# Moving the last value tile into a free part of bank 5, the copy of Q ahead of the exponential, and the products of probabilities and values into one piece

### Which function is being tuned?

```python
for i in range(L):
    y = _attention(_norm(x), encoder_outputs, decoder_encoder_times_dist, enc_dec_attn_bias, ...)
    x = x + y
    y = jax.nn.relu(_norm(x) @ Wf1[i] + bf1[i]) @ Wf2[i] + bf2[i]
    x = x + y
...
def _attention(x, src, dist, bias, Wq, Wk, Wv, Wo, Wth, bth, Wto, bto):
    q = jnp.einsum('bfd,dnh->bfnh', x, Wq) * H ** (-0.5)
    k = jnp.einsum('btd,dnh->btnh', src, Wk)
    v = jnp.einsum('btd,dnh->btnh', src, Wv)
    hbias = jax.nn.relu(dist[..., None] @ Wth + bth)
    qs_bias = (hbias @ Wto + bto)[..., 0]
    logits = jnp.einsum('btnh,bfnh->bnft', k, q)
    logits = logits + bias + qs_bias[:, None]
    w = jax.nn.softmax(logits, axis=-1)
    out = jnp.einsum('bnft,btnh->bfnh', w, v)
    return jnp.einsum('bfnh,nhd->bfd', out, Wo)
```

### What was edited?

V3 leaves bank 6. It is made in columns 128 to 255 of bank 5, right behind group 3 of unit k = 0 (group 3 is one tile of 65 rows and fills only columns 0 to 127), and ScalarE copies it with that group. ScalarE copies Q ahead of the exponential of unit k = 0. The products of probabilities and values of units k = 1 and 3 are made in one piece of 13 tiles ahead of groups 0 and 1, where before 8 tiles stood ahead of these and 5 behind. The value tiles of bank 7 are made ahead of groups 2 and 3, where before they stood behind. The first pair has no group in its unit 0, so V3 is made there by itself; the counts of groups shift by one for that. The load of the next weights now waits for group 3 of unit k = 0 and for V2.

```diff
@@ -46,12 +46,12 @@
-FIRST = ("XN1", "XN2", "V3", "H0", "H1")
+FIRST = ("XN1", "XN2", "H0", "H1")
 BANK6 = {
-    "OPENING": (("Q",), ("V3",), (), ("PVa",)),
-    "MIDDLE": (("Q",), ("V3", "PVb"), ("O",), ("PVa",)),
-    "SIXTH": (("Q",), ("V3", "PVb"), ("XN1", "O"), ("PVa",)),
-    "SECOND": (("XN2", "Q"), ("V3", "PVb"), ("H0", "O"), ("H1", "PVa")),
+    "OPENING": (("Q",), (), (), ("PVa",)),
+    "MIDDLE": (("Q",), ("PVb",), ("O",), ("PVa",)),
+    "SIXTH": (("Q",), ("PVb",), ("XN1", "O"), ("PVa",)),
+    "SECOND": (("XN2", "Q"), ("PVb",), ("H0", "O"), ("H1", "PVa")),
 }
 BANK7 = {
     "OPENING": (("V2",), ("QK",), ("V0",), ("V1",)),
@@ -126,6 +126,12 @@
     if name in ("PVb", "O"):
         return p - 1
     return p
+def groups_turned(s, u):
+    return (s * UNITS + u) * 4 - 3
 def weights_row(s, p):
@@ -353,7 +359,9 @@
             def pair(s, p, kind, q):
-                sp.wait_ge(six, number("V3", kind, q, p) + 1)
+                sp.wait_ge(turned, 1 if kind == "OPENING" else groups_turned(s, 4 * p) + 4)
+                apart(sp)
+                sp.wait_ge(seven, number("V2", kind, q, p) + 1)
                 apart(sp)
                 sp.dma_start(wpair[:, p % 2], d["wpair"][weights_row(s, p + 2)]).then_inc(w_ld[p % 2], 16)
                 if p == PAIRS - 1:
@@ -566,8 +574,6 @@
                 elif name == "Q":
                     weights_there(s, p)
                     last = mat(ps[:, 0:S], wpair[:, p % 2, 0, :], xnT[:, 0], start=True, stop=True)
-                elif name == "V3":
-                    last = mat(psum[0:LAST, 6, 0:P], ctxT_in[:, T - LAST:T], wpair[:, p % 2, 2, :], start=True, stop=True)
                 elif name == "O":
                     pe.wait_ge(wo_ld[p % 2], 32 * (s * (PAIRS // 2) + (p // 2 + 1)))
@@ -622,23 +628,29 @@
                                        start=(part == 0), stop=(part == 2))
                     last.then_inc(scores, 1)
-            def unit_turn(s, u, groups):
-                n = s * UNITS + (u - 1)
+            def last_value(p):
+                return mat(psum[0:LAST, 5, P:2 * P], ctxT_in[:, T - LAST:T], wpair[:, p % 2, 2, :], start=True, stop=True)
+            def unit_turn(s, u, groups, p, k):
+                before = groups_turned(s, u)
                 for g in groups:
                     if g == 0:
-                        pe.wait_ge(exped, n + 1)
-                    pe.wait_ge(turn_copied, 4 * n + (g + 1))
+                        pe.wait_ge(exped, s * UNITS + u)
+                    pe.wait_ge(turn_copied, before + (g + 1))
                     for i, t in enumerate(tiles_of(g)):
                         m = rows_of(t)
                         last = turn(psum[0:m, 4 + g % 2, i * P:(i + 1) * P], prob[:, (u - 1) % 2, t * P:t * P + m])
+                    if g == 3 and k == 0:
+                        last = last_value(p)
                     last.then_inc(turned, 1)
             def both_pv(s, u, n, p, tiles):
                 if 0 in tiles:
                     pe.wait_ge(six_copied, n)
-                    pe.wait_ge(turn_copied, 4 * (s * UNITS + (u - 2)) + 6)
+                    pe.wait_ge(turn_copied, groups_turned(s, u - 1) + 6)
                 for t in tiles:
                     m = rows_of(t)
                     for h in range(2):
@@ -668,21 +680,22 @@
                     by_halves = mains and mains[0][0:2] == "PV"
                     if by_halves:
                         n = number(mains[0], kind, q, p)
-                        both_pv(s, u, n, pair_of(mains[0], p), range(0, 8))
+                        both_pv(s, u, n, pair_of(mains[0], p), range(TT))
                     if turns:
-                        unit_turn(s, u, (0, 1))
-                    if by_halves:
-                        both_pv(s, u, n, pair_of(mains[0], p), range(8, TT))
+                        unit_turn(s, u, (0, 1), p, k)
                     else:
+                        pe.wait_ge(turn_copied, 1)
+                        last_value(p).then_inc(turned, 1)
+                    if not by_halves:
                         for name in mains:
                             bank6(name, s, number(name, kind, q, p), pair_of(name, p))
-                    if "QK" in names7:
-                        bank7("QK", s, number("QK", kind, q, p), pair_of("QK", p), number("Q", kind, q, p))
+                    for name in names7:
+                        if name == "QK":
+                            bank7("QK", s, number("QK", kind, q, p), pair_of("QK", p), number("Q", kind, q, p))
+                        else:
+                            bank7(name, s, number(name, kind, q, p), pair_of(name, p))
                     if turns:
-                        unit_turn(s, u, (2, 3))
-                    for name in names7:
-                        if name != "QK":
-                            bank7(name, s, number(name, kind, q, p), pair_of(name, p))
+                        unit_turn(s, u, (2, 3), p, k)
             pe.wait_ge(ctxT_ld, 16)
             pe.wait_ge(w_ld[0], 16)
...
@@ -803,15 +816,19 @@
                 fun(prob[:, k % 2, :], prob[:, k % 2, :], ACT.Exp, scale=-1.0, bias=nm[:, k:k + 1],
                     accum_out=rsum[:, parity, k:k + 1]).then_inc(exped, 1)
-            def unit_copy(s, u, groups):
-                n = s * UNITS + (u - 1)
+            def last_value_copy(p):
+                return fun(value[0:LAST, p % 2, TT - 1, :], psum[0:LAST, 5, P:2 * P], ACT.Copy)
+            def unit_copy(s, u, groups, p, k):
                 for g in groups:
-                    act.wait_ge(turned, 4 * n + (g + 1))
+                    act.wait_ge(turned, groups_turned(s, u) + (g + 1))
                     ts = tiles_of(g)
                     m = rows_of(ts[-1])
-                    fun(probT[0:m, (u - 1) % 2, ts[0]:ts[-1] + 1, :],
-                        psum[0:m, 4 + g % 2, 0:len(ts) * P].rearrange("p (t q) -> p t q", q=P), ACT.Copy
-                        ).then_inc(turn_copied, 1)
+                    last = fun(probT[0:m, (u - 1) % 2, ts[0]:ts[-1] + 1, :],
+                               psum[0:m, 4 + g % 2, 0:len(ts) * P].rearrange("p (t q) -> p t q", q=P), ACT.Copy)
+                    if g == 3 and k == 0:
+                        last = last_value_copy(p)
+                    last.then_inc(turn_copied, 1)
             def value_copy(name, n, p):
@@ -849,14 +866,17 @@
                     turns = kind != "OPENING" or k >= 1
                     bias_relu((s + 1) * HID + u, k % 2, dist[:, (s + 1) % 2], slice(0, 1))
                     if turns:
-                        unit_copy(s, u, (0, 1))
+                        unit_copy(s, u, (0, 1), p, k)
+                    else:
+                        act.wait_ge(turned, 1)
+                        last_value_copy(p).then_inc(turn_copied, 1)
+                    if k == 0:
+                        query_copy(number("Q", kind, q, p))
                     if p == PAIRS - 1 and k == 2:
                         split_high(s + 1, (s + 1) % 2)
                     unit_exp(s, u, k, p % 2)
                     if turns:
-                        unit_copy(s, u, (2, 3))
-                    if k == 0:
-                        query_copy(number("Q", kind, q, p))
+                        unit_copy(s, u, (2, 3), p, k)
             split_high(0, 0)
             act.wait_ge(half_set, 1)
@@ -1058,8 +1078,6 @@
                 dve.wait_ge(six, n + 1)
                 if name in ("XN1", "XN2"):
                     last = v.tensor_copy(xnT[:, int(name == "XN2")], ps[:, 0:S])
-                elif name == "V3":
-                    last = v.tensor_copy(value[0:LAST, p % 2, TT - 1, :], ps[0:LAST, 0:P])
                 elif name in ("PVa", "PVb"):
                     last = v.tensor_copy(outT[:, int(name == "PVb"), :], ps[:, 0:P])
                 elif name == "O":
...
```

More of the change, by code:

```diff
@@ L702, in _ @@
             pe.wait_ge(mo_x, 1)
-            pe.wait_ge(turn_copied, 4 * (STEPS * UNITS + 4 * AHEAD - 2) + 6)
+            pe.wait_ge(turn_copied, groups_turned(STEPS, 4 * AHEAD - 1) + 6)
             pe.wait_ge(six_copied, IN6["opened"] + STEPS * IN6["turn"])
@@ L1109, in unit_add @@
                 if not (isinstance(n, int) and n < 2):
-                    dve.wait_ge(turned, 4 * s * UNITS + 4 * (u - 1))
+                    dve.wait_ge(turned, groups_turned(s, u - 1) + 4)
                 for c, (lo, hi) in enumerate(((0, CUT), (CUT, T))):
```

### What did one profiled run look like?

The page is one execution under the profiler, slowest core; times in us unless marked ns, Lnnn a source line. Parts: engine busy times, 40 slices in busy tenths (PEclk is TensorE's granted clock), DMA queues, the critical chain, the costliest instruction groups (busy, mean ns, idle before and its releaser), DMA issues.

```text
span 4682.7 us, 99991 instructions
## 1 busy us (share of the span) xinstructions
PE 4014.4 (86%) x32633; PEld 3550.4 (76%) x32633; DVE 3537.6 (76%) x5707; ACT 3093.3 (66%) x4693; POOL 931.0 (20%) x1055
## 2 busy tenths in 40 slices
PE   5769889898988989898988888898989889898968
PEld 4658778787877878787877777787878778787864
DVE  6767777777787878777777877777777877787777
ACT  4757767676766767676766767676767666676751
POOL 0002222121222222221222212221212222222210
PEclk8669999999999999999999999999999999999989
DMA  1017656565666666565656666565656666665650
GB/s 53 1 53 139 118 111 141 106 130 119 130 121 126 120 114 130 113 133 112 133 116 128 118 127 122 108 141 107 130 116 131 120 126 119 114 130 113 132 109 27
DMA packets 212401, 531.47 MB, mean 113 GB/s; under 512 B 27408, under 2 KB 67344, under 8 KB 211856
## 3 DMA queue, kind: packets, MB, share of 16 engines
q0 software_dynamic: 145152, 413.20, 48.4%
q1 hardware_dynamic: 66704, 111.38, 7.8%
HBM read 110.29 MB, written 1.05 MB: 24 GB/s over the span
## 4 chain that ended last, share of the span: by engine, by line
PE 62%; issue 18%; DVE 5%; ACT 4%; POOL 1%; DVEq 1%; ACTq 1%; DMA 0%; POOLq 0%
PE banks L619 24%; PE banks L645 14%; PE banks L468 12%; PE banks L601 4%; PE banks L594 3%; PE banks L575 2%; ACT q_sb L828 2%; ACT probT L812 2%; DVE prob L1116 1%; PE banks L570 1%; DVE relu L929 1%; ACT prob L803 1%; PE banks L582 1%; POOL sd L428 1%; DVE xcur L1073 1%
## 5 line engine op out<-in xcount | busy, mean ns | idle before, releaser
L812 ACT ACTIVATE probT<-banks 128x512 f32<-128x512 f32 (+1 forms) x2076 | 951.8, 510 | 1092.2 <-PE banks L468 1091.4
L439 POOL DMA_DIRECT2D nb_next<-relu x1008 | 880.4, 977 | 3216.3 <-DVE relu L929 2334.8
L619 PE MATMUL banks<-ctxT,qk_sb 128*128 (+1 forms) x6240 | 1394.1, 377 | 82.1 <-issue 82.1
L619 PEld LDWEIGHTS banks<-ctxT,qk_sb 128*128 128x128 f32 x6240 | 1222.3, 207 | 89.5 <-issue 85.7
L1116 DVE CUSTOM_DVE_ANT_0 prob<-banks,nb_cur 128x1200 f32<-128x1200 f32 x520 | 731.7, 1407 | 629.7 <-PE banks L619 623.6
L923 DVE SCALAR_TENSOR_TENSOR nb_next<-relu,slope,nb_next 128x1601 f32<-128x1601 f32 x551 | 1032.9, 1880 | 3.3 <-DVE nb_next L923 1.0
L468 PE MATMUL banks<-ident,prob 128*128 128x128 f32 (+1 forms) x6939 | 982.3, 281 | 45.8 <-ACT nb_cur L782 43.0
L468 PEld LDWEIGHTS banks<-ident,prob 128*128 128x128 f32 (+1 forms) x6939 | 801.5, 143 | 252.6 <-issue 142.0
L760 ACT ACTIVATE relu<-dist,neg_knot 128x1601 f32 (+2 forms) x552 | 941.8, 1707 | 63.6 <-DVE nb_next L923 41.8
L803 ACT ACTIVATE prob<-prob,nm 128x1601 f32<-128x1601 f32 x520 | 848.9, 1633 | 166.0 <-DVE nm L1116 166.0
L645 PE MATMUL banks<-probT,value 128*64 128x128 f32 (+1 forms) x13468 | 864.1, 279 | 0.5 <-ACT probT L812 0.5
(11 more groups left out here) (150 smaller groups left out, 2461.8 us busy)
## 6 DMA issues: line engine op xcount, KB each, us to landing
nb_next<-relu POOLq DMA_DIRECT2D x504, 400.5 KB, 5.8
nb_next<-relu POOLq DMA_DIRECT2D x504, 400.0 KB, 4.0
dist<-in_fside SPq DMA_DIRECT2D x18, 1601.0 KB, 11.1
wpair<-in_wpair SPq DMA_DIRECT2D x132, 192.0 KB, 3.6
maskb<-in_mask SPq DMA_DIRECT2D x19, 800.5 KB, 6.4
ctxT_in<-in_ctxT SPq DMA_DIRECT2D x17, 800.5 KB, 9.1
wf<-in_wf SPq DMA_DIRECT2D x34, 256.0 KB, 6.5
wo<-in_wo SPq DMA_DIRECT2D x262, 32.0 KB, 3.0
```

What stands on the lines that cost most here:

```text
L439: nc.gpsimd.dma_start(nb_next[:, BY_DMA, lo:hi], relu[:, u % 2, BY_DMA, lo:hi], accum_op=ALU.add).then_inc(added[i], 16)
L619: last = mat(psum[:, 3 * c + i, 0:z - a], qk_sb[:, parity, qp, k % 2, (k // 2) * P:(k // 2 + 1) * P].bitcast(F32R), ctxT[:, s % 2, cp, a:z ...
L812: fun(probT[0:m, (u - 1) % 2, ts[0]:ts[-1] + 1, :], psum[0:m, 4 + g % 2, 0:len(ts) * P].rearrange("p (t q) -> p t q", q=P), ACT.Copy).then ...
```

### How long did it take before?

| What | Value |
|---|---|
| median of 3 runs | 4694.36 us (4682.95 to 4710.04) |
| profiled execution, its own time | 4684.47 us |
| its span | 4682.7 us |
| TensorE matmul (PE) busy | 4014.4 us, 86% |
| VectorE (DVE) busy | 3537.6 us, 76% |
| ScalarE (ACT) busy | 3093.3 us, 66% |
| GpSimd (POOL) busy | 931.0 us, 20% |
| mean granted TensorE clock | 0.932 of full speed |
| software DMA queue (bias terms) | 48.4% of 16 engines' span |
| chain that ended last | PE 62%, issue 18%, DVE 5%, ACT 4% |

### What was predicted before the run?

TensorE was taken to bound the layers; 333, 157, 50 and 40 us sum to 580 us, less a tenth to a fifth: some 500 us gained, 4190 us, 8 times in 10 between 4070 and 4390.

### Faster or slower?

Change in run time: -9.5%.

The changed kernel takes 4247.91 us (median, 4246.51 to 4254.1) against 4695.42 us: ratio 0.9048, 95% interval 0.9021 to 0.9076, 447.5 us gained. Its profiled execution took 4246.63 us, its span is 4244.7 us.

What follows compares the result with a forecast made beforehand.

Steps and rivals of the forecast that it cites:

- the whole wait of 333 us goes: On TensorE ahead of V3: nearly the whole wait for the copy of Q goes, 333 us.
- scores behind the gap give back 157 us: Scores behind V3's wait, slowed by a lower clock: 3.63 us return to 2.42, 130 times 1.21 us, 157 us.
- 50 us from V3 itself: V3 on TensorE: of its 0.69 us perhaps 0.4 is saved each time, 50 us.
- 40 us from whole products: Products of probabilities and values in one piece: two switches a piece saved on TensorE, estimated at 40 us.
- some 80 us come back as waits: In the layers: a tenth to a fifth of the 580 us sum does not arrive, leaving some 500 us gained.
- The other side: Units 1 and 3: late turned groups cause mutual waits, 260 times about 2 us, ending near 4720 us; slower 0.03.

### Why was the prediction right in kind and 58 us too hopeful?

The main cause of the gain: before, TensorE's first instruction in unit 1 of every pair was the last value tile, V3, which goes into a bank that still held Q, and ScalarE copied Q only after that unit's exponential and turned groups. TensorE stood 332.7 us in 130 such waits, with scores behind V3 that needed nothing from it, and ran slower after 72 of them. Moving V3 alone into another bank, behind the last turned group of unit 0, brought the time from 4692 to 4307 us; copying Q earlier alone brought 4343 us; the new order of TensorE's work alone 4631 us. All three together give 4248 us. The first two are two remedies for one wait: both together, without the order, gave 4290 us, 17 us less than V3 moved alone, and the changed kernel without the early copy took 4253 us, which cannot be told from it. The early copy with the new order, V3 left in its place, was not run.

Point by point:

- The forecast that the whole wait of 333 us goes: right. In the trace after V3 has no idle time ahead of it.
- The forecast that scores behind the gap give back 157 us, 130 times 1.21 us: the step that failed. It took one pair, where the scores took 3.63 us against 2.42, for all of them. In the trace before, the scores behind V3 took 3.3 to 4.4 us in 72 pairs and 2.4 in the other 58, in all 98 us more than undisturbed ones, 0.75 us a pair. Of that some 28 us came back: in the changed kernel 20 sets of scores take 3.2 to 4.0 us behind waits for VectorE. So all scores together became 67.7 us shorter (1394.1 to 1326.4). The clock was rightly named as a cause: filling the gap with scores made twice, V3 still behind them, gained 108 us net, and TensorE's other instructions together then took some 143 us less, an estimate from its busy time; the forecast had laid more than that on the scores alone.
- The forecast of 50 us from V3 itself: it became 15.3 us shorter (65.1 to 49.8). It too went by one pair, where V3 took 0.69 us; on average over all pairs it took 0.50 us before and 0.38 after.
- The forecast of 40 us from whole products, which rested on no row: near what the order is worth in the time. The order put back alone cost 42 us; alone on the kernel before it gained 61 us. In TensorE's busy time it is worth more, 95.9 us with the order alone (products 59.8, turns 25.1, QK, the queries times the key weights, 13.1 of it), but 41.9 us of that returned as idle time. The products' 70.4 us in the changed kernel are not the order's alone: with V3 moved alone they were 13.8 us shorter (864.1 to 850.3).
- The forecast that some 80 us come back as waits: right. The products wait 60.7 us more, mostly for the copy of V3, which ScalarE makes behind the exponential, and the scores 29.7 us more: 90 us.
- The other side, turned groups so late behind whole products that exponential, VectorE and scores wait on each other: the scores' wait for VectorE came to 38.7 us in all, against the 520 us (260 times 2) that this would have taken. TensorE stayed the bound, 93% busy in the layers, with VectorE at 83%.

Added up over the two traces, TensorE's idle time fell by 238.6 us and its busy time by 199.4, 438.0 us of span; the medians differ by 447.5. That the time came out within 58 us of the forecast is in part luck: scores and V3 gave 83 us of the 207 forecast for them, and products, turns and QK together 98.9 us where 40 were put down.

### What carries over to other kernels?

Look in the list of waits for a small instruction at the head of a stage that waits for a buffer while the large one behind it waits for nothing: on an engine that runs its program in order, the whole wait is that of the large one. Here a free corner of another bank ended it, and so did an earlier copy of what stood in the way. Two remedies for one wait do not add up (385 and 349 us alone, 402 together), so price the second by what the first leaves. A duration behind a gap is to be averaged over all its instances before it is multiplied by their number.

### What did the runs show of the hardware?

V3's waits of 2.56 us on average, one a pair, were followed by the lower level of TensorE's clock in many pairs, but not in all: in 72 of 130 the scores behind V3 took 3.3 to 4.4 us. The length of the wait does not by itself tell the two apart. In the trace before two pairs follow each other with the same 2.15 us, and the scores take 3.98 us in the one and 2.44 in the other (L570 is V3, L619 the scores; start, length, and in brackets the wait):

```profile
514.11 0.43 PE L570 MATMUL banks<-wpair,ctxT_in 128*65 128x128 f32 x2 [2.15 <-ACT q_sb L828]
514.30 3.98 PE L619 MATMUL banks<-ctxT,qk_sb 128*128 x12
...
545.77 0.43 PE L570 MATMUL banks<-wpair,ctxT_in 128*65 128x128 f32 x2 [2.15 <-ACT q_sb L828]
545.96 2.44 PE L619 MATMUL banks<-ctxT,qk_sb 128*128 x12
```

In another pair of the kernel before the clock can be read along the way. There V3 began at 2009.96 us behind a wait of 2.51 us, and the scores behind it took 3.63. The first stretch lies between the end of the gap and V3's end, the second on the scores that follow, the third on the scores of unit 0 ahead of the gap (the stretch, its length, TensorE's matmul and weight load busy on the scores' line alone, granted clock, DMA share, GB/s):

```profile
2009.95:2010.35 0.40, 0.05 (x1) 0.12 (x1) 0.50 0.00 0
2010.35:2013.95 3.60, 3.58 (x12) 3.24 (x12) 0.64 0.63 123
2002.10:2004.60 2.50, 2.42 (x12) 2.12 (x12) 1.00 0.65 115
```

V3 ran at 0.50 of 2.4 GHz, that is at 1.2 GHz; ahead of the gap the level was full. Cut finer (busy of PE, PEld, DVE, ACT, POOL; granted clock; DMA share; GB/s), the scores began at the lower level and ended at the full one:

```profile
2012.35:2012.95 0.60, 0.60 (x3) 0.59 (x3) 0.00 (x0) 0.00 (x0) 0.00 (x0) 0.50 0.76 142
...
2013.35:2013.95 0.60, 0.60 (x6) 0.34 (x6) 0.37 (x1) 0.00 (x0) 0.00 (x0) 1.00 1.13 254
```

The Trainium skill, "TensorE: Matmul & The Clock Gate", section "What's actually happening", found the gate at half rate or full rate only, at no level between, and the stretches agree with it: 0.50 and 1.00 are whole stretches at one level, 0.64 is a mixture of both.

In the changed kernel such a wait can still be followed by slow scores, here one of 2.44 us for VectorE (L625 is the scores):

```profile
785.60 4.01 PE L625 MATMUL banks<-ctxT,qk_sb 128*128 x12 [2.44 <-DVE nmA L1134]
```

Making the scores of unit 1 a first time in the gap, 1560 matmuls whose results are thrown away, made the kernel before 2.25% faster (0.9775): work put into a gap that was there anyway cost less here than the clock that it kept up gave back.
